# Order of the opening's tiles and weight jobs, and of the last tokens' work in attention's first group, in a macaron transformer block

## What was changed

The opening list replaces "four tiles, then six jobs" by "x0, x1, job 0, x2, job 1, x3, jobs 2 to 5" on TensorE, ScalarE and VectorE, and the cut of gate's `a` factor moves behind the second tile's. Up's four merges (jobs 6 to 9) move from between the first gate and the first up product to the middle of the first gate product (step 0.5). Job 10 (down's lora) and job 11 (gate's second lora, now below `EARLY`) move from behind the first up product to ahead of it. In attention's first group the statistics, scalings, transposes and value products of the last tokens are put at other scores, and GpSimd's reciprocal deviation comes after four units instead of one.

```diff
-    EARLY = 11
+    EARLY = 12
...
         if g == 0:
-            return [(at, ("stats", j, 0)) for j, at in enumerate((1, 2, 3, 4))] + \
-                   [(at, ("scale", j, 0)) for j, at in enumerate((10, 11, 12, 13))] + \
-                   [(at, ("x1", j, 0)) for j, at in enumerate((14, 16, 18, 20))] + \
-                   [(at, ("product", QC + 1, k)) for k, at in enumerate((24, 27, 30, 33))]
+            return [(at, ("stats", j, 0)) for j, at in enumerate((2, 5, 8, 11))] + \
+                   [(at, ("scale", j, 0)) for j, at in enumerate((15, 17, 19, 21))] + \
+                   [(at, ("x1", j, 0)) for j, at in enumerate((18, 21, 24, 27))] + \
+                   [(at, ("product", QC + 1, k)) for k, at in enumerate((30, 32, 34, 36))]
...
+        if at == 0.5:
+            return range(WeightMerge.GATES, WeightMerge.EARLY - 2)
         if at == 1:
-            return range(WeightMerge.GATES, WeightMerge.EARLY - 1)
+            return (WeightMerge.EARLY - 2, WeightMerge.EARLY - 1)
         if at == 2:
-            return (WeightMerge.EARLY - 1, *merge.slots[0], *merge.slots[1])
+            return (*merge.slots[0][1:], *merge.slots[1])
...
+    OPENING = [("x", 0), ("x", 1), ("job", 0), ("x", 2), ("job", 1), ("x", 3)]
+    OPENING += [("job", n) for n in range(2, WeightMerge.GATES)]
...
         if at % 1:
-            return []
+            return [("merge", n, 0) for n in jobs(t, at)]
...
-        for j in range(TILES):
-            fill(uses[j], XT + j % 2, j)
-        for n in range(WeightMerge.GATES):
-            merge.transpose_merge(pe, n)
+        for kind, n in OPENING:
+            if kind == "x":
+                fill(uses[n], XT + n % 2, n)
+            else:
+                merge.transpose_merge(pe, n)
...
     def scalar(act):
         merge.load_lora(act, gate, up, down)
-        merge.stack_a_high(act, 0)
-        for j in range(TILES):
-            norm.cut_high(act, 0, j, XT + j % 2)
-        for n in range(WeightMerge.GATES):
-            merge.cut_high(act, n)
+        for kind, n in OPENING:
+            if kind == "x":
+                norm.cut_high(act, 0, n, XT + n % 2)
+            else:
+                merge.cut_high(act, n)
+            if (kind, n) == ("x", 1):
+                merge.stack_a_high(act, 0)
         merge.stack_a_high(act, 1)
...
             turn(t, STEP * c)
+            turn(t, STEP * c + 0.5)
             act.wait_ge(gate_ps, n + 1)
...
         norm.aggregate(dve, 0)
-        merge.stack_a_low(dve, 0)
         for j in range(TILES):
             norm.scale(dve, 0, j)
-        for j in range(TILES):
-            norm.cut_low(dve, 0, j, XT + j % 2)
-        for n in range(WeightMerge.GATES):
-            merge.cut_low(dve, n)
+        for kind, n in OPENING:
+            if kind == "x":
+                norm.cut_low(dve, 0, n, XT + n % 2)
+            else:
+                merge.cut_low(dve, n)
+            if (kind, n) == ("x", 1):
+                merge.stack_a_low(dve, 0)
         merge.stack_a_low(dve, 1)
...
-                if (g, u) == (0, 1):
+                if (g, u) == (0, BANK // P):
                     norm1.reciprocal_deviation(pool, PROJECTED)
```

## The computation

```python
def _matmul_lora(x, w, a, b, scale=1.0):
    out = jnp.einsum('bsd,hd->bsh', x, w)
    out = out + jnp.einsum('bsr,hr->bsh', jnp.einsum('bsd,rd->bsr', x, a), b) * scale
    return out
...
gate = _matmul_lora(x, gate_w, gate_a, gate_b)      # 512 -> 1376, rank 16
up = _matmul_lora(x, up_w, up_a, up_b)
hidden = jax.nn.silu(gate) * up
out = _matmul_lora(hidden, down_w, down_a, down_b)  # 1376 -> 512
...
x = x + 0.5 * _L0_ffn_ref(_layernorm(x, axis=-1), ...)
x = x + _L0_attn_ref(_layernorm(x, axis=-1), ...)
x = x + 0.5 * _L0_ffn_ref(_layernorm(x, axis=-1), ...)
```

## The kernel as it stood

| what | value |
|---|---|
| median of 3 runs | 1364.58 us (1363.79 to 1364.72) |
| profiled execution, its span | 1364.53 us, 1362.5 us |
| TensorE busy | 1325.2 us (97%) |
| VectorE busy | 748.1 us (55%) |
| ScalarE busy | 519.2 us (38%) |
| GpSimd busy | 286.8 us (21%) |
| TensorE busy in 0-10, 10-20, 20-30, 30-40, 40-50 us | 0, 3.38, 7.80, 6.94, 8.35 us |
| granted clock in 30-40, 40-50, 50-60 us | 1.00, 0.66, 1.00 |
| attention's first group | from about 504 to 540 us |

### One profiled run, no edit

The page is one execution under the profiler, slowest core; times in us unless marked ns, Lnnn a source line. Parts: engine busy times, 40 slices in busy tenths (PEclk is TensorE's granted clock), DMA queues, the critical chain, the costliest instruction groups (busy, mean ns, idle before and its releaser), DMA issues.

```text
span 1362.5 us, 19574 instructions
## 1 busy us (share of the span) xinstructions
PE 1325.2 (97%) x7017; PEld 877.2 (64%) x7017; DVE 748.1 (55%) x1954; ACT 519.2 (38%) x992; POOL 286.8 (21%) x315
## 2 busy tenths in 40 slices
PE   4899999999999999999999999999999999999999
PEld 3788888888887653333333333334778888788886
DVE  5443534445345778888899999983722222222212
ACT  3322222222212126677777777776211111112111
POOL 1111133134114111333322112112011111111111
PEclk9899999999999999999999999999999999999999
DMA  5212104064012510443234443436560010200100
GB/s 180 94 38 73 63 12 132 22 259 142 2 49 66 117 38 6 71 73 58 52 55 67 85 125 55 67 104 209 196 242 0 31 62 1 93 1 0 62 1 31
DMA packets 95648, 103.28 MB, mean 76 GB/s; under 512 B 50640, under 2 KB 58832, under 8 KB 94784
## 3 DMA queue, kind: packets, MB, share of 16 engines
q1 hardware_dynamic: 92112, 101.68, 27.6%
q10 hardware_dynamic: 3440, 0.36, 0.2%
HBM read 67.08 MB, written 34.41 MB: 74 GB/s over the span
## 4 chain that ended last, share of the span: by engine, by line
PE 90%; DVE 6%; issue 3%; ACT 1%; ACTq 1%; POOLq 0%; DVEq 0%; POOL 0%
PE psum L1858 18%; PE psum L1203 17%; PE psum L1179 9%; PE psum L1832 9%; PE psum L1742 9%; PE psum L1721 8%; PE psum L826 8%; PE psum L463 4%; PE psum L1456 3%; PE psum L340 2%; DVE masked_scores L847 1%; DVE rowmax L841 1%; PE psum L475 1%; PE psum L254 1%; PE psum L244 1%
## 5 line engine op out<-in xcount | busy, mean ns | idle before, releaser
L1891 ACT ACTIVATE probs<-psum 128x512 f32<-128x512 f32 (+1 forms) x608 | 304.7, 584 | 86.1 <-PE psum L1721 83.1
L847 DVE CUSTOM_DVE_ANT_0 masked_scores<-psum,mask 128x128 bf16<-128x128 f32 (+3 forms) x512 | 232.0, 484 | 39.1 <-PE psum L826 35.6
L826 PE MATMUL psum<-k_stack,q_stack 96*128 96x512 bf16 (+3 forms) x768 | 227.8, 328 | 6.6 <-DVE rowmax L847 3.1
L1721 PE MATMUL psum<-q_stack,k_stack 98*128 98x512 bf16 (+1 forms) x608 | 219.6, 371 | 0.3 <-ACT probs L1891 0.3
L841 DVE TENSOR_REDUCE rowmax<-psum 128x1 f32<-128x512 f32 x256 | 175.8, 687 | 5.5 <-PE psum L826 4.6
L1742 PE MATMUL psum<-probs,v_ones 128*32 128x512 f32 (+3 forms) x1536 | 150.6, 494 | 0.4 <-POOL probs L1675 0.4
L1675 POOL TENSOR_SCALAR_AFFINE_SELECT probs<-probs 128x512 f32<-128x512 f32 x128 | 82.0, 641 | 311.9 <-ACT probs L1891 311.9
L2064 DVE SCALAR_TENSOR_TENSOR ffn_hid<-ffn_hid,psum 128x512 f32<-128x512 f32 (+1 forms) x44 | 30.2, 687 | 188.5 <-ACT ffn_hid L1925 188.5
L826 PEld LDWEIGHTS psum<-k_stack,q_stack 96*128 96x128 bf16 x768 | 72.2, 98 | 92.4 <-issue 18.6
L1721 PEld LDWEIGHTS psum<-q_stack,k_stack 98*128 98x128 bf16 x608 | 57.0, 97 | 114.8 <-ACT probs L1891 81.3
L1681 POOL TENSOR_TENSOR ffn_hidL<-ffn_hid,ffn_hidH 128x512 fp32r<-128x512 f32 (+1 forms) x44 | 56.9, 1293 | 337.0 <-ACT ffn_hidH L1931 337.0
(11 more groups left out here) (157 smaller groups left out, 2571.8 us busy)
## 6 DMA issues: line engine op xcount, KB each, us to landing
q_stack<-q_parts SPq DMA_DIRECT2D x90, 128.0 KB, 4.4
q_parts<-parts SPq DMA_DIRECT2D x48, 128.0 KB, 1.8
ffn_x<-L_attn_x SPq DMA_DIRECT2D x4, 1024.0 KB, 6.0
ffn_res<-L_attn_x SPq DMA_DIRECT2D x4, 1024.0 KB, 8.2
x<-ffn_res SPq DMA_DIRECT2D x16, 256.0 KB, 2.1
context<-ctx_out SPq DMA_DIRECT2D x64, 64.0 KB, 2.7
o_res<-x SPq DMA_DIRECT2D x4, 1024.0 KB, 7.0
ctx_sb<-context SPq DMA_DIRECT2D x16, 256.0 KB, 6.7
```

Source lines behind the costliest of these rows:

```text
L826: self.nc.tensor.matmul(self.psum[:, bank, self.columns(n)], self.q[g % SLOTS][0:SROWS, hh, P * qt:P * qt + P], self.k[g % SLOTS][0:SROWS, ...
L847: self.nc.vector.tensor_tensor_reduce(out=self.unused[:, n % plan.SRING, 0:keys], in0=scores, in1=self.mask[:, BANK - keys:BANK], scale=1. ...
L1721: nc.tensor.matmul(st_tile(g, n), k[slot][0:MROWS, P * kt:P * kt + P], q[slot][0:MROWS, hh:hh + together, q0:q0 + w], start=True, stop=Tru ...
L1891: nc.scalar.activation(probs_tile(g, u)[:, hh:hh + together, 0:units[u][2]], st_tile(g, a), ACT.Exp, scale=DH ** -0.5).then_inc(st_free, 1)
```

## Timing with the edit

New time over old: 0.994, so faster.

The kernel after takes 1355.99 us (median of 4 runs, 1355.36 to 1357.27) against 1364.59 us (1363.79 to 1364.72): 8.6 us less, a ratio of 0.994 with a 95% interval of 0.9927 to 0.9954. Forecast were 1357.5 us.

What follows compares the result with a forecast made beforehand. TensorE was taken to bound the kernel (busy 1325 of 1362 us), so only its idle time pays: opening about 6.1 us plus attention's first group 1 us, 1364.6 - 7.1 = 1357.5 us, range 1353.5 to 1360.5.

Steps and rivals of the forecast that it cites:

- The factor's cut held up the scaling: Opening: VectorE waits 4.84 us for ScalarE's LoRA cut; scaling can start at 11.4 instead of 15.37, 4.0 us earlier.
- First gate product: Opening: following the queues, gate's first product starts at 22.7 instead of 27.28 us, 4.6 us earlier.
- The term of the turns: Opening: interleaving tiles and jobs hides part of the LoRA jobs' cuts under transposes, 0.6 us of the 4.6.
- Up's merges inside gate's product: Before up's first product: the merges cover most of TensorE's 1.40 us wait for upL, 1.2 us.
- The way on to down's first merge: Wait at 40.57: the 2.22 us mostly stay, as down's factor still passes ScalarE and VectorE; 0.3 us gained.
- The half clock at 42 to 50 us: Granted clock of 0.66 at 40 to 50 us may heal, up to 3 us more, or come earlier.
- Attention's first group: VectorE 97% busy while TensorE does 3.51 of 5 us; 1 us of idle time expected back.
- The forecast mechanism: Attention's first group: statistics, scalings and tiles thinned out over the order, value product holding its bank for less time; 1 us.
- The way to the other side: Half clock over opening's products costs 4 us, value product stalls second group; gain halved, about 1363.5 us, unchanged; same 0.05.

## Afterwards

### Why the prediction was right, and where its steps were off

The main cause of the 8.6 us (1364.59 to 1355.99) is the opening: it gave 7.3 us in the trace (the last tokens' residual at 494.44 us instead of 501.73) and 6.6 us in the times with the opening's part alone (1357.82 us against 1364.43). Its largest term is that VectorE no longer waits 4.84 us for the cut of a small LoRA factor ahead of scaling the tiles: the scaling starts 3.84 us earlier. The rest came from attention's first group: 1.3 us in the trace, and 1.0 us in the times with that part alone, with an interval that reaches to nothing. Behind both, TensorE is busy without a break for hundreds of microseconds, so an idle microsecond taken out at the start is one off the end. Step by step:

- **The factor's cut held up the scaling: right.** The forecast put the scaling at 11.4 us, as GpSimd's deviation was ready then; it starts at 11.53 us. With the cut put back in front, and all else as after, VectorE waits 4.84 us again, the scaling starts at 15.57 us, and the time is 1359.98 us, 4.0 us more, of which the trace puts 3.1 us down to it.
- **First gate product, 4.6 us forecast, 5.12 us measured (22.16 us): right in the main.** The prediction gave 4.0 us to the factor's place and 0.6 us to tiles and jobs taking turns. With the factor moved but four tiles first the product stands at 25.29 us, 2.0 us better than before, and with the turns but the factor in front at 25.24 us, also 2.0 us better. The first of these figures is held down by slow merges (the transposes and sums that turn gate's weights). In that execution (of the kernel that took 1358.59 us) they ran at half speed until about 22.5 us (1.05 us for four transposes that take 0.60 us later), although the profile's clock column reads 1.00 there. With TensorE kept busy by idle transposes ahead of the tiles, and the same order, the merges ran at full speed, the product stood at 23.20 us and the kernel took 1357.52 us. In the kernel before, which also has its tiles first, the merges ran at full speed as well. So at equal speed the factor's place gives 4.1 us (27.28 to 23.20) and the turns behind it 1.0 us (23.20 to 22.16); taken the other way round, the turns give 2.0 us and the factor 3.1 us. The term of the turns was put too low, by 0.4 us or more. The Trainium skill (TensorE: Matmul & The Clock Gate, Part 1: The HAM clock gate) calls the throttled clock the default that activity releases, at a moment that varies; the traces agree, as the eight transposes of the first two tiles take 1.94 us in every kernel without the added transposes (1.11 us with them) and the rise to full speed came about 4 to 10 us behind the first of them.
- **Up's merges inside gate's product, 1.2 us forecast, 0.78 us measured.** The wait of 1.40 us ahead of up's product went as a whole, but two further LoRA jobs, 0.79 us of transposes (27.73 to 28.52 us), went ahead of up's product with the change, and the prediction left them out of its sum.
- **The way on to down's first merge, 0.3 us forecast, 0.89 us measured: mis-sized, and the wait misread.** TensorE waits 2.22 us there in both kernels, but the equal length is chance. Before, the wait ended with VectorE's cut of down's transposed `b` factor (done at 40.43 us, the merge at 40.57), which stood behind the cut of down's `a` factor and a hidden chunk's product. With its LoRA job ahead of up's product the `b` cut is done by about 30.6 us, and the merge follows the `a` cut (done at 33.67 us, the merge at 33.78). That cut passes ScalarE and VectorE, as the prediction had it; what it missed is that the other one leaves the path. Over both steps 1.5 us were forecast and 1.67 us measured. Undoing this part alone (the merges and both LoRA jobs back in their old places) lost 0.79 us at up's product and 1.67 us at down's first merge, and the kernel took 1358.55 us, 2.6 us more than with the whole change.
- **The half clock at 42 to 50 us, up to 3 us of gain left open: it did not heal.** It stands at 34 to 41 us now (granted clock 0.51). It gave 0.5 us all the same, from down's merge to the last tokens' residual (6.79 to 7.29 us gained), by where it falls: from down's first merge to the second chunk's gate product it takes 7.35 us instead of 7.01 (33.78 to 41.13, and 40.57 to 47.58), while that product, whose matmuls stand end to end, took 3.62 us partly under it and takes 2.78 us free of it. This is read from the two traces and was not tested by a run.
- **Attention's first group, 1.0 us forecast, 1.3 us measured.** TensorE's waits there fell from 3.91 us to 2.61 us. The forecast mechanism is borne out in the main: the waits that end with a row maximum of VectorE fell from 3.49 to 1.11 us. What it left out is that others took part of their place: a wait of 0.52 us for the transfer of the values, which were not waited for before, and 0.98 us instead of 0.42 us ahead of the last tokens' transposes. Which of the moved items (statistics, scalings, transposes, value product) did it was not tested apart. VectorE is still nearly always busy in that stretch (9.86 of 10 us from 501 to 511 us).
- **The way to the other side did not come about as told, but half of it exists.** The value product did not stall the second group (its wait is 0.77 us before and after). But the clock can fall in attention's first group: it did in three of the eight profiled executions, of the opening alone, of attention alone and of the one with up's merges put back. Where it fell, the way from residual to value copy was 0.3 us longer in the one with the old order of that group (38.6 us instead of 38.3) and 0.7 and 1.0 us longer in the two with the new one (37.7 and 37.9 us instead of 36.95). The prediction's figure for this side, 1363.5 us, does not follow from its own terms: half of its 7.1 us of gain, less the 4 us, gives about 1365 us, and half of what is left behind the 4 us gives 1363.0.

Open: each kernel was profiled in one execution, so how often the start is slow for long, whether the order of tiles and jobs has any part in it, and how often the clock falls in attention's first group, is not known. The times of the kernel with tiles first spread over 3.9 us, which fits such a chance but doesn't prove it.

### What to carry to other kernels

In a kernel whose engine is saturated from some point on, look at the opening by the order of each engine's program: work that is needed late but stands first (here a small factor's cut, waiting for its load and a table) delays all behind it, and here moving it back cost nothing that the runs show. What one repair is worth depends on the other (the turns gave 2.0 us with the factor in front and 1.0 us with it moved), so test each with the other in place as well as without. Before two kernels are compared place by place, see that equal instructions take equal time in both: one slow start made an order look 2.1 us worse. A wait of the same length before and after need not be the same wait: see what ends it. And when moving jobs into a gap, follow where they came from, and what waited for them there.

### What the runs showed of the hardware that was not expected

- TensorE's slow start is seen in the durations and not in the clock column: four transposes took 1.05 us at 19.75 us and 0.60 us at 23.20 us of one kernel while the column read 1.00. Compare the durations of equal shapes before trusting it.
- Transposes alone brought the full speed: of 42 in a row on the identity, the first 28 took 421 ns each, up to about 8 us, and the others 273 ns. The Trainium skill (TensorE: Matmul & The Clock Gate, Part 4: PE-mode transpose) says that transposes do not engage the full clock; the measurement with f32 transposes is against it here.
- The gain of work at the start did not last for the clock: behind those transposes TensorE waited 2.24 us and 1.51 us, and the granted clock read 0.76 and 0.50 in the two stretches from 14 to 18 us; eight LoRA transposes there took 1.92 us.
- At full speed or at half, the opening's tiles and LoRA transposes cost the gate product about the same: with eight LoRA transposes in 1.84 us (kernel before) and in 1.06 us (attention's part alone), the wait behind them for VectorE's cut was 0.70 and 1.34 us, and the first merge came 6.80 and 6.65 us behind the first transpose.
